# One row normalization in place of two ahead of a relative attention

## The diff under test

There is one measurement, one power and one normalization of a tile, straight from x4 to h1; h0 and its statistics are gone. The one norm of tile j+2 stands in round j (`measured_item`): its measurement and power where the first ones were (b = 1), the normalization where the first was (b = 2); tile 0 alone goes in round -3, and round -2 has none. The third raw weight is loaded ahead of tile 2.

```diff
+        def measured_item(j):
+
+            return 0 if j == -3 else j + 2 if j >= -1 and j + 2 < NJ else None
+
...
             def load(j):
                 if j:
 
-                    sp.wait_ge(normalized[0], j * K4)
+                    sp.wait_ge(normalized, j * K4)
                 sp.dma_start(x4[:, :, :], rows(x_d, j)).then_inc(x_in, 16)
...
             load_raw(1)
             load(1)
+            load_raw(2)
             load(2)
-            load_raw(2)
             load(3)
...
-                if b == 1 and known(j + 3):
-                    power(0, j + 3)
+                if b == 1 and measured_item(j) is not None:
+                    power(measured_item(j))
 
                 if b == (0 if j == -2 else 3) and known(j + 2):
                     scale(j + 2)
-                if b == 3 and known(j + 3):
-                    power(1, j + 3)
...
+            def normalize(j):
+                act.wait_ge(rstd_ready, 2 * (j + 1))
+                if j:
+
+                    act.wait_ge(h_ready, 2 * j)
                 for k in range(K4):
...
+                    nc.scalar.activation(h1[:, k], x4[:, k], ACT.Identity, bias=shift[:, k:k + 1],
+                                         scale=rstd[:, k:k + 1]).then_inc(normalized, 1)
...
-                    if known(j + 2):
-                        second_norm(j + 2)
...
-                    if known(j + 3):
-                        first_norm(j + 3)
+                    if measured_item(j) is not None:
+                        normalize(measured_item(j))
...
+                nc.vector.tensor_scalar(var[:, :], mv[:, :, 1], 1.0 + LN_EPS, LN_EPS * LN_EPS, ALU.mult, ALU.add).then_inc(var_ready, 1)
+                nc.vector.tensor_scalar(nmean[:, :], mv[:, :, 0], -1.0, None, ALU.mult).then_inc(var_ready, 1)
...
-                    if known(j + 3):
-                        measure_rows(j + 3)
+                    if measured_item(j) is not None:
+                        measure_rows(measured_item(j))
...
-                if b == 3:
...
-                    if known(j + 3):
-                        measure_again(j + 3)
```

More of the change, by code:

```diff
@@ L2494, in relative_attention @@
         x4, xf = sb("x4", [P, B, C]), sb("xf", [P, 2, C])
[L2496 to L2499, removed]
+        stats, mv = sb("stats", [P, K4, 6]), sb("mv", [P, K4, 2])
+        var, rstd = sb("var", [P, K4]), sb("rstd", [P, K4])
+        nmean, shift, nhalf = sb("nmean", [P, K4]), sb("shift", [P, K4]), sb("nhalf", [P, K4])
+        h1, h = sb("h1", [P, B, C]), sb("h", [P, B, C])
         ident, gamma, beta, bout = sb("ident", [P, P]), sb("gamma", [P, C]), sb("beta", [P, C]), sb("bout", [P, C])
@@ L2529, in relative_attention @@
         x_in, xf_in, stored = sem("x_in"), [sem("xf_in0"), sem("xf_in1")], [sem("stored0"), sem("stored1")]
-        measured, var_ready = [sem("measured1"), sem("measured2")], [sem("var1_ready"), sem("var2_ready")]
-        rstd_ready, normalized = [sem("rstd1_ready"), sem("rstd2_ready")], [sem("normalized1"), sem("normalized2")]
+        measured, var_ready, rstd_ready, normalized = sem("measured"), sem("var_ready"), sem("rstd_ready"), sem("normalized")
         h_ready, turned, hT_hi_ready, hT_lo_ready = sem("h_ready"), sem("turned"), sem("hT_hi_ready"), sem("hT_lo_ready")
@@ L2620, in _, with power @@
             pool.wait_ge(consts, 2)
-            def power(n, j):
-                pool.wait_ge(var_ready[n], 2 * (j + 1))
+            def power(j):
+                pool.wait_ge(var_ready, 2 * (j + 1))
                 if j:
[L2626 to L2629, removed]
+                    pool.wait_ge(normalized, j * K4)
+                nc.gpsimd.tensor_tensor(rstd[:, :], var[:, :], nhalf[:, :], ALU.pow).then_inc(rstd_ready, 1)
+                pool.wait_ge(rstd_ready, 2 * j + 1)
+                nc.gpsimd.tensor_tensor(shift[:, :], nmean[:, :], rstd[:, :], ALU.mult).then_inc(rstd_ready, 1)
             def scale(j):
-                pool.wait_ge(normalized[1], (j + 1) * K4)
+                pool.wait_ge(normalized, (j + 1) * K4)
                 if j == 0:
@@ L2676, in turned_in @@
                 nc.scalar.copy(flat(hT_hi[:, j % NT]), tp[:, :]).then_inc(hT_hi_ready, 1)
[L2678 to L2690, removed]
+            def normalize(j):
+                act.wait_ge(rstd_ready, 2 * (j + 1))
                 if j:
                     act.wait_ge(h_ready, 2 * j)
-                normalize(1, j, h0, h1)
+                for k in range(K4):
+                    nc.scalar.activation(h1[:, k], x4[:, k], ACT.Identity, bias=shift[:, k:k + 1],
+                                         scale=rstd[:, k:k + 1]).then_inc(normalized, 1)
             def take_query(j, b):
@@ L2753, in _ @@
         def _(dve):
[L2754 to L2758, removed]
             def measure_rows(j):
                 dve.wait_ge(x_in, (j + 1) * 16)
[L2762 to L2766, removed]
+                if j:
+                    dve.wait_ge(rstd_ready, 2 * j)
+                done = j * 2 * K4
+                for k in range(K4):
+                    nc.vector.bn_stats(stats[:, k, :], x4[:, k, :]).then_inc(measured, 1)
+                dve.wait_ge(measured, done + K4)
+                for k in range(K4):
+                    nc.vector.bn_aggr(mv[:, k, :], stats[:, k, :]).then_inc(measured, 1)
+                dve.wait_ge(measured, done + 2 * K4)
+                nc.vector.tensor_scalar(var[:, :], mv[:, :, 1], 1.0 + LN_EPS, LN_EPS * LN_EPS, ALU.mult, ALU.add).then_inc(var_ready, 1)
+                nc.vector.tensor_scalar(nmean[:, :], mv[:, :, 0], -1.0, None, ALU.mult).then_inc(var_ready, 1)
             def low(n):
```

## The computation

```python
def _layernorm(x, axis=-1, eps=1e-05):
    m = jnp.mean(x, axis=axis, keepdims=True)
    v = jnp.var(x, axis=axis, keepdims=True)
    return (x - m) / jnp.sqrt(v + eps)
...
    mu = jnp.mean(x, axis=-1, keepdims=True)
    var = jnp.mean((x - mu) ** 2, axis=-1, keepdims=True)
    h = (x - mu) * jax.lax.rsqrt(var + 1e-05) * gamma + beta
...
x = x + _L0_attn_b_ref(_layernorm(x, axis=-1), ...)
```

## Where the time went without the edit

| | |
|---|---|
| time, median of 3 runs | 2406.9 us (2398.05 to 2413.82) |
| profiled execution, its own time as the span of its slowest core (core 3) | 2403.6 us |
| granted TensorE clock, median of die 0 and die 1 | 0.922 and 0.923 |
| busy in the span: TensorE, VectorE, ScalarE, GpSimd | 87%, 66%, 42%, 27% |
| first measurement of a row in this stage (VectorE) | 1783.88 us |
| first copy of a query out of PSUM (ScalarE) | 1822.85 us |
| last product of the dots (GpSimd) starts | 2050.09 us |

### Its profile

How to read it: one execution, slowest core, us unless ns; L and a number is a source line. 1 busy time by engine, 2 the same in 40 slices (tenths; PEclk the granted TensorE clock), 3 DMA queues, 4 the chain that set the end, 5 groups by cost and what they waited for, 6 DMA issues and landing times. The chain is left out here.

```text
span 2403.6 us, 31375 instructions; the slowest of 8 cores (2388.7 to 2403.6 us)
## 1 busy us (share of the span) xinstructions
PE 2096.0 (87%) x11010; PEld 1459.4 (61%) x11010; DVE 1576.1 (66%) x3370; ACT 1012.4 (42%) x1544; POOL 644.4 (27%) x602
## 2 busy tenths in 40 slices
PE   6898769999999999999474899999947999559968
PEld 5787635555555555554262889898945777444446
DVE  5887668888888888886175444444436886457633
ACT  3444416666666666666352222222214332016720
POOL 3456731111100000000045233333336553024310
PEclk9999959999999999999775899999977999768979
DMA  4035963433422422421443110101031000154210
GB/s 118 9 88 151 224 130 60 69 64 72 80 37 48 77 36 42 66 37 19 116 145 126 43 41 21 41 21 40 8 109 48 23 19 9 53 151 106 72 46 9
DMA packets 100272, 160.62 MB, mean 67 GB/s; under 512 B 13492, under 2 KB 67892, under 8 KB 99478
## 3 DMA queue, kind: packets, MB, share of 16 engines
q1 hardware_dynamic: 92150, 131.87, 24.5%
q0 software_dynamic: 7968, 26.75, 3.4%
HBM read 103.98 MB, written 54.01 MB: 66 GB/s over the span
## 5 line engine op out<-in xcount | busy, mean ns | idle before, releaser
L1161 DVE TENSOR_REDUCE f_fa_pm<-f_fa_ring 128x1 f32<-128x512 f32 x1152 | 727.3, 682 | 145.7 <-PE f_fa_ring L1240 143.9
L1132 ACT ACTIVATE f_fa_probs<-f_fa_score 128x1024 f32<-128x1024 f32 (+1 forms) x640 | 566.6, 936 | 391.4 <-PE f_fa_score L1258 391.2
L1240 PE MATMUL f_fa_ring<-f_fa_ks,f_fa_qs 96*128 96x512 f32 x1152 | 482.3, 459 | 47.3 <-DMA f_fa_ks<-ffn_qk 44.4
L1240 PEld LDWEIGHTS f_fa_ring<-f_fa_ks,f_fa_qs 96*128 96x128 f32 x1152 | 210.3, 195 | 340.6 <-DVE f_fa_pm L1161 248.0
L1258 PE MATMUL f_fa_score<-f_fa_qs,f_fa_ks 98*128 98x512 f32 x1152 | 368.3, 402 | 0.5 <-DMA f_fa_qs<-f_fa_nlo 0.4
L1271 PE MATMUL f_fa_acc<-f_fa_probs,f_fa_va 128*32 128x512 f32 (+1 forms) x2560 | 315.6, 565 | 0.9 <-ACT f_fa_probs L1132 0.9
L1258 PEld LDWEIGHTS f_fa_score<-f_fa_qs,f_fa_ks 98*128 98x128 f32 x1152 | 219.5, 192 | 57.4 <-ACT f_fa_probs L1132 12.8
L1090 POOL COPY f_fa_va<-f_fa_values 128x256 f32<-128x256 f32 x40 | 15.7, 395 | 672.7 <-PE f_fa_acc L1271 647.8
L1271 PEld LDWEIGHTS f_fa_acc<-f_fa_probs,f_fa_va 128*32 128x32 f32 x2560 | 50.6, 108 | 116.7 <-issue 92.6
L1887 DVE SCALAR_TENSOR_TENSOR fe_acc<-fe_ex,fe_row,fe_acc 128x256 f32<-128x256 f32 x132 | 63.8, 483 | 86.7 <-PE fe_ex L1962 83.4
L1806 POOL TENSOR_TENSOR fe_hl<-fe_v,fe_hh 128x384 fp32r<-128x384 f32 x88 | 88.7, 1015 | 102.9 <-ACT fe_hh L1845 102.7
(11 more groups left out here) (444 smaller groups left out, 4272.6 us busy)
## 6 DMA issues: line engine op xcount, KB each, us to landing
f_fa_ks<-ffn_qk SPq DMA_DIRECT2D x160, 128.0 KB
f_fa_qs<-ffn_qk SPq DMA_DIRECT2D x128, 128.0 KB
f_fa_raw<-w POOLq DMA_DIRECT2D x20, 512.0 KB, 4.2
fe_row<-sorted_rows SPq DMA_DIRECT2D x11, 780.0 KB, 4.5
ffn_qk<-fr_hi SPq DMA_DIRECT2D x32, 256.0 KB, 4.3
ffn_qk<-fr_lo SPq DMA_DIRECT2D x32, 256.0 KB, 5.1
f_fa_values<-ffn_values SPq DMA_DIRECT2D x5, 1024.0 KB, 9.2
fr_x<-x SPq DMA_DIRECT2D x8, 512.0 KB, 11.0
```

The costliest lines, as they stand in the source:

```text
L1132: nc.scalar.activation(probs[(2 * k + h) % 4][:, :], score[h][:, :], ACT.Exp, scale=SCALE).then_inc(exp_done, 1)
L1161: nc.vector.tensor_reduce(pm[:, j // 2 % 2, j // 4, j % 2:j % 2 + 1], bank(x)[:, :], AX.X, ALU.max).then_inc(ring_read, 1)
L1240: nc.tensor.matmul(bank(x)[:, :], qs[u % NB][0:R, h, p * P:(p + 1) * P], ks[u % NB][0:R, h, half * G:(half + 1) * G], start=True, stop=Tru ...
```

## Forecast, written ahead of the run

TensorE bounds the rounds; weight arrival, then the chain through GpSimd, ScalarE and VectorE, bounds the start. Gains of 5.5 + 1.5 + 0.9, about 8 us, gave 2399 us; it predicted 2398 us, range 2387 to 2408.

## On the chip

Run time stayed within half a per cent, down by 0.42%.

The kernel takes 2398.86 us (median of 10 runs, 2395.31 to 2402.07) against 2408.12 us. The medians differ by 9.3 us. The recorded ratio, which leaves out the executions in which one die ran at a lower clock (two of the kernel before took 2531.67 and 2542.08 us), is 0.9958 with a 95% interval of 0.9941 to 0.9975, that is 10.1 us less (6.0 to 14.2). The profiled execution has a span of 2397.5 us on its slowest core, now core 7; before it was core 3 with 2403.6 us.

A forecast was written before the change was run, and what follows sets the result against it.

The forecast's parts named there:

- A steady round gains 0.17 us: Steady rounds: one without the second measurement takes 30.30 us against 30.47, so 0.17 us a round, 0.9 us over five.
- Tile 0's transposed copy comes earlier without tile 1's norm ahead of it: Pipeline start, ScalarE: taking the first transposed tile, at 1809.41 before, can come about 3.5 us earlier.
- the first query 5.5 us earlier in all: Pipeline start: one of two norms gone and the third weight loaded earlier bring the first query 5.5 us earlier.
- The first scaling waits for a weight: Pipeline start: the weight comes 5.18 us after the rows could have been ready, so tile 0's saving gives nothing.
- The third weight's earlier load helps: Pipeline start: loading the third weight earlier is counted within the 5.5 us by which the first query comes earlier.
- A norm less ahead of a query of round 0 gives 1.5 us: Round 0: a norm stands ahead of another query; its removal gives 1.5 us.
- The strongest way to a slower kernel: Tile loads wait for a norm one round later; reaching VectorE 3 us late in six rounds would give about 2425 us.

## Afterwards

### Why the prediction was right, and which term was too small

The forecast was 2398 us, about 9 us less, with the gain in the filling of the stage's pipeline and next to nothing in its steady rounds. The time is 2398.86 us, and the main cause is the shorter filling: with the second measurement, power and norm put back into the steady rounds alone, the kernel still took 0.9964 of the time before (0.9958 with the whole change); with them taken out of the steady rounds alone it took 0.9989, which can't be told from no change. What the gain goes with is the stretch from the first scaling of a tile to the first query copied by ScalarE: 25.4 us before, 18.7 us after, 18.7 us with the rounds' work put back, 25.5 us with only the rounds changed (medians of eight cores).

- *A steady round gains 0.17 us, not the 1.8 us that TensorE waits for VectorE in it (12.8 us over seven waits).* On the profiled core this held: rounds went from 30.47 to 30.30 us. It was read from the kernel before, which had a round without the second measurement, and it was that long. After, VectorE waits 2.81 us for TensorE's values where it had measured for 3.06 us; what it does next then runs beside GpSimd's scaling. The multiplication by the mask takes 1.39 us there and ends with the scaling (1904.04 and 1903.99 us in the span), while in a round without a scaling the same instruction took 0.19 us. The Trainium skill, "SBUF — State Buffer", section "Who interferes with whom", has a VectorE instruction with two SBUF inputs contend with a GpSimd instruction that reads SBUF; the trace agrees, 1.39 against 0.19 us. That wait is not new: in the same round before, the mask took 1.27 us.
- *The same term over all eight cores* is smaller than the profiled core says. Between the fourth queries of rounds 1 to 5 (32 intervals), every one took 30.44 to 30.54 us before. After, 29 took 30.3 us, but two took 31.0 and one 32.5, a mean of 30.42; with only the rounds changed twelve of the 32 took 31.0 to 32.6, a mean of 30.86. So taking the work out gained 0.08 us a round in the mean, and in the profile with only the rounds changed it lost 0.36, which fits a stage there of 315.6 us against 314.2 before. In each of these long rounds a second small VectorE instruction, right behind the mask, waited for GpSimd as well, for its next product: 1.92 to 1.94 us, where it took 0.20 in a steady round of the profiled core. Below it ends at 1865.87 us and the product at 1865.82. Timelines of VectorE and then GpSimd after, on core 1 in round 2:

```profile
1862.51 1.40 DVE L2785 TENSOR_TENSOR ra_shifted<-ra_shifted,ra_tril 128x32 f32<-128x32 f32 x1
1863.94 1.93 DVE L2788 TENSOR_TENSOR ra_sc<-ra_shifted,ra_dots 128x32 f32<-128x32 f32 x1
...
1861.45 2.40 POOL L2642 TENSOR_TENSOR ra_h<-ra_h,ra_beta 128x1024 f32<-128x1024 f32 x1
1863.93 1.89 POOL L2652 TENSOR_TENSOR ra_prod<-ra_q 128x1024 f32<-128x1024 f32 x1
```

- *Tile 0's transposed copy comes earlier without tile 1's norm ahead of it, and the first query 5.5 us earlier in all.* The mechanism was right, and this is the term that was too small. Counted from the first scaling, the copy came 4.7 us earlier (11.9 to 7.2 us; the forecast had 3.5) and the stretch from the copy to the query lost 2.0 us, about one norm of 2.07 us: 6.7 us in all. The trace before would have given nearly the whole first part: TensorE's transposes had ended at 1803.10 + 1.97 = 1805.07 us, 4.3 us ahead of the copy at 1809.41. From the stage's start only 4.0 us of the 6.7 show in the profile, since the weight that the first scaling waits for came 2.9 us later than in the profile before; with only the rounds changed and the loads in their old order it came 0.9 us later too.
- *The first scaling waits for a weight, so tile 0's shorter list gives nothing there.* This held: before, the scaling waited for that weight on every core. But the 5.18 us that the forecast took for the wait of finished rows are GpSimd's idle time; the rows were normalized only at 1793.07 + 2.07 = 1795.14 us, 3.1 us ahead of the scaling.
- *The third weight's earlier load helps.* In the profile with the old order of the two loads the stretch was 24.7 us, as ScalarE idled 6.15 us for that weight in front of the query. The kernel still took 0.9971, with weights that came early in its profile, for a reason that stayed open, so how much of the time the new order is worth isn't shown. In the kernel before, the late weight had cost nothing there, because norms filled that time: its split began at 1821.06 us right behind a norm, without idle time.
- *A norm less ahead of a query of round 0 gives 1.5 us.* It did up to the third query: from the first to the third it was 12.1 us and is 10.7 us. Up to the fourth only 0.7 us of it is left (16.5 and 15.8 us). From the first query to the last, round 0 and the steady rounds together gave 2.7 us (226.5 and 223.7 us), where 1.5 + 0.9 were forecast.
- *The strongest way to a slower kernel was a tile that arrives late, since its load waits for a norm a round later.* It didn't happen: on no core did VectorE wait for a tile in the steady rounds.

Counted from the first scaling, the measured terms come to 6.7 + 2.7 = 9.4 us, where 7.9 were forecast and 10.1 (6.0 to 14.2) measured. Counted from the stage's first memset, the profiled stage is 8.0 us shorter (314.2 and 306.2 us). The arrival of the weight, which the forecast held fixed, moved by more than some of its terms, so that the time came out within 1 us is partly luck.

### What to carry to other kernels

Before counting an engine's wait as gain, look for a round of the same kernel that already lacks the work in question: the spacing of one repeated instruction gave 30.30 us for the round of the profiled core, and 30.30 it was. Look at that spacing on every core, though: on two of the eight the same round took 31.0 us before, and such longer rounds came back after the change. Work that costs nothing in the rounds can cost its full length where a pipeline fills, for there every engine's list is a chain; look at what stands ahead of the first tile. And when a wait moves in one queue, look at what is queued behind it: with one load of a weight left in its old place, ScalarE waited 6.15 us of the shortened chain for that load in the profile, though the kernel's time did not clearly show the loss.

### What had not been expected

Once ScalarE's list was shorter, the second query was held by TensorE nearly as much as by ScalarE. The first was still held by ScalarE: its matmuls had ended by 1816.92 us, and it was copied at 1820.69 us, behind tile 1's norm, which had waited 4.84 us for GpSimd, and the split of the third weight. Busy time by stretch after, with the granted clock in the column after the engines:

```profile
1800.00:1811.00 11.00, 1.97 (x8) 1.57 (x8) 2.21 (x2) 1.74 (x2) 4.67 (x2) 0.50 0.67 245
1811.00:1822.00 11.00, 9.70 (x47) 8.51 (x48) 5.84 (x13) 5.84 (x7) 5.99 (x4) 0.66 0.15 47
1822.00:1833.00 11.00, 9.90 (x37) 7.38 (x38) 6.67 (x17) 3.02 (x4) 8.08 (x3) 0.78 0.00 1
1833.00:1844.00 11.00, 10.09 (x47) 7.98 (x46) 7.46 (x9) 4.82 (x8) 9.97 (x6) 1.00 0.24 73
```

TensorE's timeline after, the first matmuls of the first two queries:

```profile
1811.59 0.79 PE L2911 MATMUL ra_queries<-ra_wq_hi,ra_hT_hi 128*128 128x512 f32 x1 [2.36 <-DVE ra_hT_lo L2766]
...
1821.74 0.80 PE L2911 MATMUL ra_queries<-ra_wq_hi,ra_hT_hi 128*128 128x512 f32 x1 [0.71 <-ACT ra_q L2693]
```

The granted clock is 0.50 while TensorE is busy for 1.97 of 11 us, its lower level of 1.2 GHz, and 1.00 only from 1833 us on. The first query's first matmul takes 0.79 us and the ones behind it 0.63, against a mean of about 0.41 over the stage. TensorE waits only 0.71 us for the copy in front of the second query (2.72 us before): a still shorter list of ScalarE could start that query at most so much earlier.

GpSimd's power of 128x4 elements, 1.02 us when it runs alone, took 2.93 us from 1813.67 us on, beside VectorE's subtraction of 2.28 us from 1813.44 us on. That stands ahead of tile 1's norm, and so on the chain to the first query.
